# A graph network on one core: group sums of the softmax passes through one cleared PSUM area and one wide addition

**Trace summary.** How to read it: one execution, slowest core, us unless ns; L and a number is a source line. 1 busy time by engine, 2 the same in 40 slices (tenths; PEclk the granted TensorE clock), 3 DMA queues, 4 the chain that set the end, 5 groups by cost and what they waited for, 6 DMA issues and landing times. The chain is left out here.

```text
span 5328.7 us, 118318 instructions
## 1 busy us (share of the span) xinstructions
PE 3361.2 (63%) x30932; PEld 2789.5 (52%) x30933; DVE 3024.4 (57%) x8646; ACT 1642.6 (31%) x5862; POOL 3476.8 (65%) x3550
## 2 busy tenths in 40 slices
PE   1555555567777776666666636666666656666664
PEld 0444444456656664555555535555555345555554
DVE  4222222442222226777777767777777967777777
ACT  1222222332222224444444444444444311111111
POOL 1777777447777771777777627777775076666663
PEclk9666666666666665666666656666666567777776
DMA  4333333233333331334343324434342154444442
GB/s 116 107 104 104 107 104 103 67 92 103 104 107 104 103 92 53 110 108 113 108 113 108 93 63 109 113 108 113 108 112 78 40 154 140 136 138 140 137 139 82
DMA packets 331557, 564.01 MB, mean 106 GB/s; under 512 B 79101, under 2 KB 149773, under 8 KB 331438
## 3 DMA queue, kind: packets, MB, share of 16 engines
q0 software_dynamic: 124288, 289.37, 20.4%
q1 hardware_dynamic: 207170, 273.48, 16.5%
HBM read 490.38 MB, written 72.84 MB: 106 GB/s over the span
## 5 line engine op out<-in xcount | busy, mean ns | idle before, releaser
L1015 POOL DMA_INDIRECT GT<-table,srcI x3520 | 3462.6, 984 | 1736.6 <-issue 1045.7
L1328 PE MATMUL psA<-V,O 128*128 128x144 f32 (+1 forms) x4224 | 962.3, 412 | 44.7 <-DVE acc L1439 35.5
L1328 PEld LDWEIGHTS psA<-V,O 128*128 128x128 f32 x4224 | 894.1, 303 | 107.5 <-DVE acc L1439 74.4
L1439 DVE TENSOR_TENSOR acc<-acc,psA 128x144 f32 (+1 forms) x2112 | 624.8, 296 | 275.8 <-DVE acc L1439 12.3
L1056 DVE TENSOR_TENSOR acc<-acc,psA 128x1032 f32 (+1 forms) x176 | 214.7, 1220 | 687.6 <-PE psA L1135 681.6
L1180 DVE TENSOR_TENSOR prod<-psD,GT 128x1024 f32<-128x1024 f32 x88 | 107.8, 1225 | 681.1 <-DMA GT<-table,srcI 681.1
L1047 PE MATMUL psA<-zerob 1*128 1x258 bf16 (+1 forms) x704 | 178.1, 403 | 489.1 <-issue 459.8
L1319 PE MATMUL psS<-newM,Ot 128*128 128x16 bf16 (+1 forms) x6336 | 213.0, 175 | 430.6 <-DVE newM L1406 430.6
L1319 PEld LDWEIGHTS psS<-newM,Ot 128*128 128x128 bf16 x6336 | 189.5, 102 | 486.2 <-DVE newM L1406 486.2
L1262 ACT COPY nodeM<-newM 128x16 f32 x1408 | 307.8, 219 | 349.0 <-ACT nodeM L1262 225.4
L1193 PE MATMUL psD<-nodeQ,Ot 128*128 x2112 | 284.3, 263 | 136.5 <-DVE prod L1180 130.6
(11 more groups left out here) (219 smaller groups left out, 4940.4 us busy)
## 6 DMA issues: line engine op xcount, KB each, us to landing
Ob<-onehots SPq DMA_DIRECT2D x352, 256.0 KB
Ot<-onehots_turned SPq DMA_DIRECT2D x352, 256.0 KB
GT<-table,srcI POOLq DMA_INDIRECT x3520
onehots<-Ob SPq DMA_DIRECT2D x88, 256.0 KB
onehots_turned<-Ot SPq DMA_DIRECT2D x88, 256.0 KB
first<-first_dram SPq DMA_DIRECT2D x176, 64.0 KB
first_dram<-GT SPq DMA_DIRECT2D x18, 384.0 KB, 5.2
table<-GT SPq DMA_DIRECT2D x40, 144.0 KB, 1.9
```

Source lines behind the costliest of these rows:

```text
L1015: eng.indirect_dma_start(out=GT[:, p.k, j, 0:table.shape[1]], out_offset=None, in_=table, in_offset=bass.IndirectOffsetOnAxis(ap=srcI[:, p ...
L1328: ins = eng.matmul(psA[:, j, 0:VW], O[:, p.q, j, :], V[:, p.q, j, 0:VW], start=True, stop=True)
L1439: eng.tensor_tensor(a, a, psA[:, j, 0:VW], ALU.add).then_inc(added.sem, 1)
```

**Timings so far.**

| quantity | value |
|---|---|
| median of 3 runs | 5337.17 us (5335.75 to 5338.48) |
| profiled execution, its own time / span | 5330.46 us / 5328.7 us |
| busy, share of the span: PE / PEld / DVE / ACT / POOL | 63% / 52% / 57% / 31% / 65% |
| one "gat" turn, start of VALUES (L1419) to the next | 3399.87, 3410.49, 3421.20 us: 10.6 to 10.7 us |
| two "dot" turns, the same | 4705.91, 4717.98 us: 12.1 us |
| "dot", 4500 to 5000 us | 44 turns: 11.4 us each |
| the eight additions of one gat turn (L1439) | 3.40 us |
| granted TensorE clock, 3200 to 4000 us / 4400 to 5000 us | 0.64 / 0.74 |

**Computes.**

```python
def _gat_conv(x, src, dst, W, a_src, a_dst, bias):
    xh = (x @ W).reshape(N, HEADS, HEAD_DIM)
    e = jax.nn.leaky_relu(al_s[src] + al_d[dst], NEG_SLOPE)
    m = jax.ops.segment_max(e, dst, num_segments=N)
    ex = jnp.exp(e - m[dst])
    denom = jax.ops.segment_sum(ex, dst, num_segments=N)
    alpha = ex / (denom[dst] + 1e-16)
    return jax.ops.segment_sum(xh[src] * alpha[:, :, None], dst, num_segments=N).reshape(N, HID) + bias
```

**Change tried.** The sums go to places within three banks of `psA`: place = block of the step less block of the group's first step, by a register per step. All nine places are cleared by a ScalarE copy of zeros (`act_empty`) after the addition of the group before, the products accumulate into them, and VectorE adds all nine to `acc` in one instruction. The factor for the values goes to the fourth bank of `psA` by an exponential of its own, and the exponential into `V` is computed again beside it. `dve_scale` and `dve_add` become one function ahead of `dve_segmax`. A table of offsets is built once in the preparation.

```diff
+    PLACES, STRIDE, BANK = 9, 170, 512
...
+            factors = flatA[:, 3 * BANK:3 * BANK + HG].rearrange("p (g h) -> p g h", g=G)
+            places = flatA[:, 0:3 * BANK].rearrange("p (m e) -> p m e", e=BANK)[:, :, 0:3 * STRIDE]\
+                .rearrange("p m (n w) -> p m n w", w=STRIDE)[:, :, :, 0:VW]
...
+            def act_empty(eng, p):
+
+                eng.wait_ge(*added(p.g - 1))
+                apart(eng)
+                eng.copy(places, consts[:, 0:1, :].unsqueeze(1).to_broadcast([P, 3, 3, VW])).then_inc(emptied.sem, 1)
+
             def act_weight(eng, p):
+
                 eng.wait_ge(*bound(p.g))
+                eng.wait_ge(*values(p.g - 1))
+                eng.activation(factors, by_head(below[:, p.q, 0:HG]), ACT.Exp).then_inc(factor.sem, 1)
                 eng.wait_ge(*sums(p.g - 2))
                 v = V[:, p.q, :, 0:VW].rearrange("p g (h c) -> p g h c", h=h)
                 eng.activation(v[:, :, :, C:C + 1], by_head(below[:, p.q, 0:HG]).unsqueeze(3), ACT.Exp).then_inc(weight.sem, 1)
...
             def pe_sums(eng, p):
+                off = loaded(eng, "places", blk_off, p.g, G, 2 * BANK + STRIDE)
                 eng.wait_ge(*values(p.g))
+                eng.wait_ge(*weight(p.g))
                 eng.wait_ge(*onehot32(p.g))
+                eng.wait_ge(*emptied(p.g))
+                apart(eng)
                 for j in range(G):
-                    if j % 2 == 0:
-                        eng.wait_ge(*added(p.g - 1, j + 1))
-                    ins = eng.matmul(psA[:, j, 0:VW], O[:, p.q, j, :], V[:, p.q, j, 0:VW], start=True, stop=True)
+                    ins = eng.matmul(flatA[:, bass.ds(off[j], VW)], O[:, p.q, j, :], V[:, p.q, j, 0:VW], start=False,
+                                     stop=j == G - 1, skip_group_check=True)
                 ins.then_inc(sums.sem, 1)
...
             def dve_values(eng, p):
-                eng.wait_ge(*weight(p.g))
+                eng.wait_ge(*factor(p.g))
+                eng.wait_ge(*sums(p.g - 2))
                 v = V[:, p.q, :, 0:VW].rearrange("p g (h c) -> p g h c", h=h)
-                eng.tensor_tensor(v[:, :, :, 0:C], heads(GT[:, p.k, :, f0:f0 + D], h),
-                                  v[:, :, :, C:C + 1].to_broadcast([P, G, h, C]), ALU.mult).then_inc(values.sem, 1)
-
-            def dve_scale(eng, p):
-
-                b = loaded(eng, "blocks", blk, p.g, G, NB - 1)
+                eng.tensor_tensor(v[:, :, :, 0:C], heads(GT[:, p.k, :, f0:f0 + D], h), wide(factors, C), ALU.mult)\
+                   .then_inc(values.sem, 1)
+
+            def dve_add(eng, p):
+
+                b = loaded(eng, "block", blk, p.g, 1, NB - 1, G)
                 a = at_block(acc, b[0], VW).rearrange("p (h c) -> p h c", h=h)
                 eng.wait_ge(*rescale(p.g))
                 eng.wait_ge(*added(p.g - 1))
                 eng.tensor_tensor(a, a, wide(resc[:, p.q, 0:h], C + 1), ALU.mult).then_inc(scaled.sem, 1)
-                return b
-
-            def dve_add(eng, p, b):
-
                 eng.wait_ge(*sums(p.g))
                 eng.wait_ge(*scaled(p.g))
-                for j in range(G):
-                    a = at_block(acc, b[j], VW)
-                    if j:
-                        eng.wait_ge(*added(p.g, j - 1))
-                    eng.tensor_tensor(a, a, psA[:, j, 0:VW], ALU.add).then_inc(added.sem, 1)
+                to = acc[:, bass.ds(b[0], PLACES), 0:VW].rearrange("p (m n) w -> p m n w", n=3)
+                eng.tensor_tensor(to, to, places, ALU.add).then_inc(added.sem, 1)
...
                         if p.has(1):
                             act_flags(eng, p.plus(1))
+                        if p.has(-1):
+                            act_empty(eng, p.plus(-1))
                         if p.has(0):
                             act_weight(eng, p)
...
                         if p.has(-2):
-                            b = dve_scale(eng, p.plus(-2))
+                            dve_add(eng, p.plus(-2))
                         if p.has(1):
                             dve_segmax(eng, p.plus(1))
-                        if p.has(-2):
-                            dve_add(eng, p.plus(-2), b)
                         if p.has(0):
                             dve_below(eng, p)
```

More of the change, by code:

```diff
@@ L116, in program @@
         blk_rel = sb("blk_rel", [1, SP_], I32)
+        blk_off = sb("blk_off", [1, SP_], I32)
         ident = sb("ident", [P, P])
@@ L189, in program @@
             lastmax1ed, lastmax2ed, nmax, pens, tmaxed, resets, carried, forward, newMed, newM1ed, newM2ed, drop, rescale, noted, \
-            maxedge, belowed, bound, weight, values, sums, scaled, added = credited = [
+            maxedge, belowed, bound, factor, weight, values, emptied, sums, scaled, added = credited = [
                 Count(sem(name)) for name in (
@@ L194, in program @@
                     "forward", "newMed", "newM1ed", "newM2ed", "drop", "rescale", "noted", "maxedge", "belowed", "bound",
-                    "weight", "values", "sums", "scaled", "added")]
-        noted.per = added.per = G
+                    "factor", "weight", "values", "emptied", "sums", "scaled", "added")]
+        noted.per = G
         ring_rows = [Count(sem(f"rows{r}"), 1, 16 * G) for r in range(RING)]
@@ L383, in _ @@
                 do(eng.tensor_tensor, rel_g, blk_g, blk_g[:, :, 0:1].to_broadcast([1, SP_ // G, G]), ALU.subtract)
+                do(eng.tensor_copy, row[0][:, 0:SP_], blk_rel[:, :])
+                do(eng.tensor_scalar, row[1][:, 0:SP_], row[0][:, 0:SP_], 3.0, float(BANK - 3 * STRIDE), ALU.is_ge, ALU.mult)
+                do(eng.scalar_tensor_tensor, out=row[1][:, 0:SP_], in0=row[0][:, 0:SP_], scalar=float(STRIDE),
+                   in1=row[1][:, 0:SP_], op0=ALU.mult, op1=ALU.add)
+                do(eng.tensor_scalar, row[0][:, 0:SP_], row[0][:, 0:SP_], 6.0, float(BANK - 3 * STRIDE), ALU.is_ge, ALU.mult)
+                do(eng.tensor_tensor, row[1][:, 0:SP_], row[1][:, 0:SP_], row[0][:, 0:SP_], ALU.add)
+                do(eng.tensor_copy, blk_off[:, :], row[1][:, 0:SP_])
                 do(eng.tensor_copy, row[0][:, 0:SP_], blk[:, :])
@@ L1055, in add_group @@
             eng.wait_ge(*added(p.g - 1))
-            eng.tensor_tensor(a, a, psA[:, :, 0:w], ALU.add).then_inc(added.sem, G)
+            eng.tensor_tensor(a, a, psA[:, :, 0:w], ALU.add).then_inc(added.sem, 1)
         def sum_pass(table):
@@ L1471, in turn @@
                             act_onehot32(eng, p)
-                    sweep(eng, NG, turn, early=RING)
+                    sweep(eng, NG, turn, early=RING, late=1)
                 @block.tensor
@@ L1533, in softmax_pass @@
                    lastmax1ed, lastmax2ed, nmax, pens, tmaxed, resets, carried, forward, newMed, newM1ed, newM2ed, drop, rescale,
-                   maxedge, belowed, bound, weight, values, sums, scaled, added, *([staged, noted] if gat else [])), NG)
+                   maxedge, belowed, bound, factor, weight, values, emptied, sums, scaled, added, *([staged, noted] if gat else [])), NG)
             rows_closed(NG)
```

**Effect.** Slower: a run takes 11.9% more time than it did.

The changed kernel took 5974.62 us, median of 8 runs (5957.69 to 5977.65), against 5335.55 us for the kernel before in the same comparison: a ratio of 1.1195, 95% interval 1.1183 to 1.1207. It is slower by 639 us.

What follows compares the result with a forecast made beforehand. The prediction took a ring through TensorE and VectorE to bound a gat turn, with the sums newly waiting for ScalarE's clearing. 5337 + 490 (gat) + 120 (dot) = 5947 us; it predicted 5940 us, 80% between 5760 and 6060.

Steps and rivals of the forecast that it cites:

- a ring through TensorE and VectorE: Gat turns: sums, maxima, VectorE's chain to the scaling and first additions, then next sums; VectorE's shortened additions would not shorten it.
- VectorE's saved time does not count: Gat turns: additions shrink from 3.40 to about 1.5 us, but two additions used to release the sums.
- gat term: Gat turns: sums wait for ScalarE's clearing, starting about 4.3 us after scaling, not 1.0; 2.8 us a turn, 490 us.
- dot term: Dot turns: clearing hides, but the scan behind the wide addition delays products and sums; 1.4 us a turn, 120 us.
- other side: All turns: sums hidden, turns fall to GpSimd's 10.0 us of fetches, ending near 5110 us; faster by over 0.2%: 0.09.

**Why the total was forecast well and two of its terms were not.**

**The main cause.** In a gat turn the next sums (the group's products into PSUM) had needed only that VectorE had added the first two of eight places. Now they need all nine added and then cleared by ScalarE, which reaches the clearing behind its rescaling, staging and flags (small copies and an exponential). The gat turn grew from 10.72 to 13.01 us, together 398 of the 639 us. Two further runs put VectorE's segment scan back ahead of the addition and moved TensorE's register loads into an earlier wait; they took 5773.5 us with the clearing and 5377.1 us with only the first group of each pass cleared, and their gat turns 13.01 and 10.78 us: the clearing is worth 2.2 us a turn. With scan and loads left as the change has them, a second chain lies just under it: leaving out the clearing alone brought the gat turn only to 12.28 us.

**That a ring through TensorE and VectorE binds, and VectorE's saved time does not count: right, but for a little.** VectorE lost 183 us of work and waited instead. Before its first instruction on the maxima of a gat turn it stood idle for 3.64 us in the turn read. Before the change, though, its chain was nearly as long as TensorE's: in 63 of 176 gat turns the maxima waited for VectorE's last operand, 33.6 us in all, so up to that much of its time did count. In the run without the clearing, with the scan put back and the loads moved, the gat turn was 10.78 us, not shorter than the 10.72 us before. There one addition must end before the first product, so the sums start 1.96 us after VectorE's scaling of `acc`, where after two of eight additions they had started 1.02 us after it; of the 0.94 us, 0.46 come back by the shorter loads ahead of the scaling and about 0.3 by maxima that follow the sums sooner. The additions take 1.48 us instead of 3.40, and the turn is no shorter.

**The gat term, 2.8 us a turn and 490 us: right in mechanism, measured 2.29 us and 398 us.** The forecast was that the sums would wait for ScalarE's clearing behind its flags. Its pieces held: the addition took 1.50 us (forecast 1.5), the clearing 1.23 (1.3), the sums began 4.17 us after the scaling (4.3), and the loads ahead of the scaling fell from 0.84 to 0.38 us (0.5 saved). Most of the remaining difference lies in a part that the sum took as fixed: in the turns read the maxima now start 0.20 us before the modelled end of the sums, where they had started 0.08 us after it, and in other turns before the change later still, by the wait for VectorE's operand.

On ScalarE's strict order the Trainium skill, in "Perfetto Trace Analysis", section "Tensor Engine Instruction (MATMUL, LD_WEIGHTS)", notes that ScalarE and VectorE work as strict first-in, first-out queues. The trace agrees: in the turn read the addition ended at 3702.29 us, and the clearing began at 3703.40 us, 1.11 us later, behind the flags; moved ahead of the staging it began 0.11 us after the addition, and the turn fell by 0.87 us.

**The dot term, 1.4 us a turn and 120 us: this is the step that failed, set at half its size.** Measured: 2.81 us and 244 us. The forecast was that the clearing would hide, and that the segment scan, now behind the wide addition, would push TensorE's products and sums back by about 1.4 us. That the clearing would hide was right: its end was 4.9 us ahead of the sums. The scan cost what was forecast: with it alone put back ahead of the addition, the kernel took 5858.4 us and a dot turn 1.38 us less. But the net was set at 1.4 us, as if the register loads that VectorE saves would pay for most of those that TensorE gains. VectorE saved 0.43 us (1.01 to 0.58 in the turns read), while TensorE's loads stood bare for 1.21 us between the products and the sums; moved to where TensorE waits anyway, they returned 0.95 us a turn (5773.5 us).

**What the dot term left out altogether: the clock.** The granted clock of the dot pass fell from 0.73 to 0.60 of full speed, that is, TensorE spent more of the pass at 1.2 and less at 2.4 GHz, while its waits had grown; the sums took 3.54 us a turn instead of 2.81 (302.8 us for 1,369 matmul records against 241.4 us for 1,376). Of those waits, the one for the scan does not by itself explain the clock: it had grown from 83 to 168 us in the pass, fell to 45 us with the scan put back, and the clock stayed at 0.60. With the scan put back and the loads moved the clock was 0.64, the sums still took 3.52 us, and a dot turn 11.89 us, 0.48 us over before. In size this rest fits the slower sums (0.7 us), less the 0.43 us of loads that VectorE saves, plus some 0.2 us of TensorE's loads that still stood bare. And where the clearing alone was left out, the dot turn fell by 0.30 us as its sums fell by 0.32 us. But no run isolated the slower sums, nor what would bring the clock back, and that stays open.

**So the total came out by two errors that cancel:** 490 and 120 us forecast, 398 and 244 measured. That the total lay so near was luck.

**The other side, all turns at GpSimd's 10.0 us: did not come near.** The forecast allowed for the sums to turn out hidden, so that only the eight fetches of a turn (0.95 + 0.30 us each) would count. Even without the clearing, with the scan put back and the loads moved, the turns stayed at 10.78 (gat) and 11.88 us (dot).

**What to carry to other kernels.**

Count what an engine's next work waits for, not what an engine saves: eight small additions that free their places one by one let a product start after the second, and one wide addition makes it wait for all. A step that must lie between two others is costed with everything ahead of it in its engine's program; with the clearing moved up past two functions on ScalarE a turn fell by 0.87 us, with nothing else changed. Register loads cost where the engine would otherwise be working, so put them into a wait that is there in any case: that was worth 85 us here, once the scan stood ahead of the addition again.

**What the runs showed of the hardware.**

Beside a VectorE product with both operands in SBUF a GpSimd fetch took longer; beside the same product with one operand in PSUM it did not. In the kernel before (timeline, a gat turn):

```profile
3410.49 1.22 DVE L1419 TENSOR_TENSOR V<-GT,V 128x1024 f32<-128x1024 f32 x1
...
3410.97 1.56 POOL L1015 DMA_INDIRECT GT<-table,srcI  x1 [0.30 <-issue]
```

With the factor in PSUM, in the run without the clearing and with the scan put back and the loads moved:

```profile
2510.72 1.22 DVE L1448 TENSOR_TENSOR V<-GT,psA 128x1024 f32<-128x1024 f32 x1
2511.02 0.94 POOL L1024 DMA_INDIRECT GT<-table,srcI  x1 [0.30 <-issue]
```

The fetch took 1.56 us against 0.94. Between 2200 and 3000 us all 75 fetches that began during such a product took 1.56 to 1.94 us before, and all 46 took 0.94 to 0.95 us in that run. The Trainium skill, "SBUF — State Buffer", section "SBUF: two separate sides", says that a VectorE instruction with two SBUF inputs and a GpSimd operation that reads SBUF exclude each other on a shared pair of ports. These rows agree: the fetch took 0.62 us longer, and 0.74 us of the product were left when it began. It bought nothing here: by the rows GpSimd alone would need 10.0 us a turn for its eight fetches, and the ring on TensorE took 10.72 us before and 10.78 us in that run.
